# One head more of lead for the skewing transfers of a relative attention, four buffers for what they carry, and another order in SyncE's step

### What is the reference?

```python
scores = jnp.einsum('bhqd,bhkd->bhqk', Q, K) * scale
c2p = jnp.einsum('bhqd,shd->bhqs', Q, pos_key) * scale
c2p = jnp.take_along_axis(c2p, rel_pos[None, None, :, :], axis=-1)
p2c = jnp.einsum('bhkd,shd->bhks', K, pos_query) * scale
p2c = jnp.take_along_axis(p2c, p2c_pos[None, None, :, :], axis=-1)
p2c = jnp.swapaxes(p2c, -1, -2)
scores = scores + c2p + p2c
probs = jax.nn.softmax(scores, axis=-1)
ctx = jnp.einsum('bhqk,bhkd->bhqd', probs, V)
...
```

### Which lines change?

In the first attention the key side is made seven heads ahead instead of six, the correction five instead of four, and a head's arrays are loaded eight ahead instead of seven. Bands and key sides get four places in SBUF, and their writes to DRAM one semaphore for each of four places. In SyncE's step for head j the order becomes: key side j+6 written, correction j+4 written, band j+3 read, arrays of head j+8 loaded, and in every fourth step the tables of heads j+9 to j+12 and the offsets; the skewed key side j+6 is read last. Before it was: key side j+5 written, band j+2 read, correction j+3 written, head j+7 loaded, key side j+5 read. The lead-in is changed with it: one more key side and one more correction are made before the first score tile. The second attention keeps its numbers.

```diff
...
 SCORE_AHEAD, EXP_AHEAD = {0: 6, 1: 7}, {0: 4, 1: 5}
-CORR_AHEAD, KEY_AHEAD, LOAD_AHEAD = {0: 4, 1: 5}, 6, {0: 7, 1: 8}
+CORR_AHEAD, KEY_AHEAD, LOAD_AHEAD = 5, 7, 8
 E_RING = 6
...
                                 first_head(2 * (b - 4))
-                                if b < B - 1:
-                                    first_head(2 * (b - 4) + 1)
+                                first_head(2 * (b - 4) + 1)
                         write_offsets(B - 1)
                         sp.wait_ge(filled, BASE + 16 * N_FILL)
-                        sp.wait_ge(first_in, BASE + 16 * (2 * LOAD_AHEAD[0] + 4 * (UNROLL[0] // GROUP)))
+                        sp.wait_ge(first_in, BASE + 16 * (2 * LOAD_AHEAD + 4 * (UNROLL[0] // GROUP)))
                         for b in range(B):
...
                 outs = sb("outs", [128, T])
-                wide, bands = (WIN, 2) if rel else (REL, 4)
+                wide, bands = WIN if rel else REL, 4
                 corr = [sb(f"corr{i}", [128, NT, REL]) for i in range(2)]
                 band = [sb(f"band{i}", [128, NT, wide]) for i in range(bands)]
                 if rel:
                     mask = sb("mask", [128, 128], U32)
                     tab = [tabs[:, i] for i in range(unroll)]
-                    keyside = [sb(f"keyside{i}", [128, T]) for i in range(2)]
+                    keyside = [sb(f"keyside{i}", [128, T]) for i in range(4)]
                     sheared = [sb(f"sheared{i}", [128, T]) for i in range(4)]
...
                 if rel:
-                    b_written = s("b_written")
+                    b_written = [s(f"b_written{i}") for i in range(4)]
                 else:
                     e_written = [s(f"e_written{i}") for i in range(2)]
                 if rel:
-                    key_mm, key_copied, a_written = (s(n) for n in ("key_mm", "key_copied", "a_written"))
+                    key_mm, key_copied = s("key_mm"), s("key_copied")
+                    a_written = [s(f"a_written{i}") for i in range(4)]
                     sheared_in = [s(f"sheared_in{i}") for i in range(4)]
...
                         self.n = unroll * i + at
+
+                    def before(self, heads):
+
+                        return Head(self.i, self.slot - heads)
 
...
                     hold(sp, key_copied, h.n + 1)
-                    sp.dma_start(shear_a[h.slot % 4, :, SPAN:SPAN + T], keyside[h.slot % 2][:, :]).then_inc(a_written, 16)
+                    sp.dma_start(shear_a[h.slot % 4, :, SPAN:SPAN + T], keyside[h.slot % 4][:, :]).then_inc(a_written[h.slot % 4], 16)
 
                 def shear_a_read(sp, h):
 
-                    hold(sp, a_written, 16 * (h.n + 1))
+                    hold(sp, a_written[h.slot % 4], 16 * (h.use(4) + 1))
                     skew = bass.AP(shear_a.tensor, (h.slot % 4) * 128 * PITCH_A, [[PITCH_A + 1, 128], [1, T]])
...
                     dst = shear_b[h.slot % 4, :, REL:PITCH_B].rearrange("p (n c) -> p n c", n=NT)[:, :, 0:REL]
-                    sp.dma_start(dst, corr[h.slot % 2][:, :, :]).then_inc(b_written, 16)
+                    sp.dma_start(dst, corr[h.slot % 2][:, :, :]).then_inc(b_written[h.slot % 4], 16)
 
                 def shear_b_read(sp, h):
 
-                    hold(sp, b_written, 16 * (h.n + 1))
+                    hold(sp, b_written[h.slot % 4], 16 * (h.use(4) + 1))
                     skew = bass.AP(shear_b.tensor, (h.slot % 4) * 128 * PITCH_B + REL, [[PITCH_B - 1, 128], [1, NT * wide]])
-                    sp.dma_start(band[h.slot % 2][:, :, :].rearrange("p n c -> p (n c)"), skew).then_inc(band_in[h.slot % 2], 16)
+                    sp.dma_start(band[h.slot % bands][:, :, :].rearrange("p n c -> p (n c)"), skew).then_inc(band_in[h.slot % bands], 16)
 
...
                     if rel:
-                        if left > corr_ahead:
-                            shear_a_write(sp, Head(i, j + corr_ahead + 1))
-                        if left > 1:
+                        if left >= CORR_AHEAD + 1:
+                            shear_a_write(sp, Head(i, j + CORR_AHEAD + 1))
+                        if left >= CORR_AHEAD - 1:
                             hold(sp, added, 4 * (n + 1))
-                            shear_b_read(sp, Head(i, j + 2))
-                        if left > 2:
-                            shear_b_write(sp, Head(i, j + 3))
-                        if left > load_ahead - 1:
-                            hold(sp, maxed, 4 * n)
-                            head_load(sp, Head(i, j + load_ahead))
-                        if j % GROUP == 1 and left >= 10:
-                            tab_load(sp, Head(i, j + 7))
-                        if j % GROUP == GROUP - 1 and left >= 8:
+                            shear_b_write(sp, Head(i, j + CORR_AHEAD - 1))
+                        if left >= CORR_AHEAD - 2:
+                            shear_b_read(sp, Head(i, j + CORR_AHEAD - 2))
+                        if left >= LOAD_AHEAD:
                             hold(sp, maxed, 4 * (n + 1))
-                            offset_load(sp, Head(i, j + 5))
-                        if left > corr_ahead:
-                            shear_a_read(sp, Head(i, j + corr_ahead + 1))
+                            head_load(sp, Head(i, j + LOAD_AHEAD))
+                        if j % GROUP == GROUP - 1 and left >= LOAD_AHEAD + GROUP:
+                            tab_load(sp, Head(i, j + LOAD_AHEAD + 1))
+                        if j % GROUP == GROUP - 1 and left >= LOAD_AHEAD:
+                            offset_load(sp, Head(i, j + LOAD_AHEAD + 1 - GROUP))
+                        if left >= CORR_AHEAD + 1:
+                            shear_a_read(sp, Head(i, j + CORR_AHEAD + 1))
                     else:
-                        if left >= corr_ahead:
-                            edge_write(sp, Head(i, j + corr_ahead))
-                        if left >= corr_ahead - 1:
-                            hold(sp, added, 4 * (n + corr_ahead - bands))
-                            edge_read(sp, Head(i, j + corr_ahead - 1))
-                        if left >= load_ahead:
-                            if not isinstance(i, int) or n + load_ahead >= unroll:
-                                hold(sp, maxed, 4 * (n + load_ahead - unroll + 1))
-                            head_load(sp, Head(i, j + load_ahead))
+                        if left >= CORR_AHEAD:
+                            edge_write(sp, Head(i, j + CORR_AHEAD))
+                        if left >= CORR_AHEAD - 1:
+                            hold(sp, added, 4 * (n + CORR_AHEAD - bands))
+                            edge_read(sp, Head(i, j + CORR_AHEAD - 1))
+                        if left >= LOAD_AHEAD:
+                            if not isinstance(i, int) or n + LOAD_AHEAD >= unroll:
+                                hold(sp, maxed, 4 * (n + LOAD_AHEAD - unroll + 1))
+                            head_load(sp, Head(i, j + LOAD_AHEAD))
                     if weighed and j % GROUP == GROUP - 1:
...
                             edge_read(sp, Head(0, 1))
-                            for j in range(2, corr_ahead):
+                            for j in range(2, CORR_AHEAD):
                                 edge_write(sp, Head(0, j))
-                                if j + 3 < load_ahead:
+                                if j + 3 < LOAD_AHEAD:
                                     head_load(sp, Head(0, j + 3))
-                                if j < corr_ahead - 1:
+                                if j < CORR_AHEAD - 1:
                                     edge_read(sp, Head(0, j))
                         if rel:
-                            for j in range(2):
-                                shear_a_write(sp, Head(0, j))
-                                shear_a_read(sp, Head(0, j))
-                            for j in range(2):
-                                shear_b_write(sp, Head(0, j))
-                                shear_a_write(sp, Head(0, j + 2))
-                                shear_b_read(sp, Head(0, j))
-                                shear_a_read(sp, Head(0, j + 2))
+                            shear_a_write(sp, Head(0, 0))
+                            shear_a_write(sp, Head(0, 1))
+                            shear_a_read(sp, Head(0, 0))
+                            shear_a_write(sp, Head(0, 2))
+                            shear_a_read(sp, Head(0, 1))
+                            shear_a_write(sp, Head(0, 3))
+                            shear_a_read(sp, Head(0, 2))
+                            shear_a_read(sp, Head(0, 3))
+                            shear_b_write(sp, Head(0, 0))
+                            shear_a_write(sp, Head(0, 4))
+                            shear_b_write(sp, Head(0, 1))
+                            shear_a_write(sp, Head(0, 5))
+                            shear_b_read(sp, Head(0, 0))
+                            shear_a_read(sp, Head(0, 4))
                             shear_b_write(sp, Head(0, 2))
```

(51 more changed lines are left out.)

### What does the profiler show before the change?

The page is one execution under the profiler, slowest core; times in us unless marked ns, Lnnn a source line. Parts: engine busy times, 40 slices in busy tenths (PEclk is TensorE's granted clock), DMA queues, the critical chain, the costliest instruction groups (busy, mean ns, idle before and its releaser), DMA issues. The chain is left out here.

```text
span 2090.0 us, 44501 instructions
## 1 busy us (share of the span) xinstructions
PE 1741.7 (83%) x11694; PEld 1049.1 (50%) x11694; DVE 1447.2 (69%) x3484; ACT 1476.3 (71%) x2600; POOL 79.7 (4%) x102
## 2 busy tenths in 40 slices
PE   5359999889898988874760899999999994999998
PEld 3135555555555555543540555656655652545544
DVE  5348888878888888854982888889888882324422
ACT  4338888888888888863871899999999992223222
POOL 0000000000000000001530000000000000000000
PEclk8659999999999999996985899999999997999999
DMA  6758888888888888846787777777777763100100
GB/s 192 240 169 258 253 255 253 261 245 253 257 258 255 254 245 253 255 124 170 249 300 232 199 215 213 211 211 213 214 211 214 211 164 101 35 20 25 35 5 10
DMA packets 432880, 404.38 MB, mean 193 GB/s; under 512 B 38522, under 2 KB 354098, under 8 KB 432690
## 3 DMA queue, kind: packets, MB, share of 16 engines
q1 hardware_dynamic: 432817, 403.66, 66.1%
HBM read 227.09 MB, written 175.77 MB: 193 GB/s over the span
## 5 line engine op out<-in xcount | busy, mean ns | idle before, releaser
L891 ACT ACTIVATE a_prob<-bank,a_negmax 128x512 f32<-128x512 f32 x1024 | 733.5, 716 | 81.6 <-DVE a_negmax L828 79.7
L828 DVE TENSOR_REDUCE a_negmax<-bank 128x1 f32<-128x512 f32 x1024 | 699.1, 683 | 0.1
L711 PE MATMUL bank<-a_ident,a_prob 128*128 128x128 f32 x4096 | 645.1, 280 | 53.2 <-ACT a_probt L898 43.9
L898 ACT COPY a_probt<-bank 128x512 f32<-128x512 f32 x1024 | 615.7, 602 | 82.4 <-PE bank L711 69.0
L711 PEld LDWEIGHTS bank<-a_ident,a_prob 128*128 128x128 f32 x4096 | 449.9, 141 | 172.9 <-ACT a_probt L898 69.1
L820 DVE TENSOR_TENSOR bank<-bank,a_band 128x128 f32<-128x128 f32 (+3 forms) x1024 | 350.5, 342 | 123.4 <-PE bank L692 68.9
L690 PE MATMUL bank<-a_stks 74*128 74x192 bf16 (+7 forms) x1024 | 324.4, 317 | 10.0 <-ACT a_prob L891 9.8
L724 PE MATMUL bank<-a_probt,a_vs 128*32 128x512 f32 x2048 | 273.9, 609 | 15.0 <-ACT a_probt L898 15.0
L690 PEld LDWEIGHTS bank<-a_stks 74*128 74x128 bf16 (+1 forms) x1024 | 100.3, 98 | 233.2 <-ACT a_prob L891 204.6
L808 DVE COPY_PREDICATED bank<-a_mask,bank 128x128 f32<-128x128 uint32 (+1 forms) x512 | 139.3, 272 | 90.7 <-PE bank L696 90.6
L692 PE MATMUL bank<-a_stks 74*128 74x320 bf16 (+5 forms) x768 | 200.9, 262 | 0.0
(11 more groups left out here) (176 smaller groups left out, 1568.9 us busy)
## 6 DMA issues: line engine op xcount, KB each, us to landing
a_band<-shear_b SPq DMA_DIRECT2D x128, 512.0 KB, 4.3
shear_a<-a_keyside SPq DMA_DIRECT2D x128, 256.0 KB, 3.3
a_sheared<-shear_a SPq DMA_DIRECT2D x128, 256.0 KB, 3.9
shear_b<-a_corr SPq DMA_DIRECT2D x128, 256.0 KB, 4.7
shear_e<-a_corr SPq DMA_DIRECT2D x128, 256.0 KB, 2.3
a_band<-shear_e SPq DMA_DIRECT2D x128, 256.0 KB, 3.3
a_stks<-stack SPq DMA_DIRECT2D x256, 96.0 KB, 2.5
a_stks<-stack SPq DMA_DIRECT2D x384, 48.0 KB, 2.6
```

Source lines behind the costliest of these rows:

```text
L711: last = pe.transpose(turned_bank[k][:, n * 128:(n + 1) * 128], prob[h.slot % 2][:, n, k * 128:(k + 1) * 128], ident[:, :])
L828: v.tensor_reduce(negmax[h.slot % 2][:, n:n + 1], score[:, :], AX.X, ALU.max, negate=True).then_inc(maxed, 1)
L891: nc.scalar.activation(prob[h.slot % 2][:, n, :], score[:, :], ACT.Exp, bias=negmax[h.slot % 2][:, n:n + 1]).then_inc(exped, 1)
L898: nc.scalar.copy(probt[h.slot][:, k, :], turned_bank[k][:, :]).then_inc(copied, 1)
```

### How fast was the old version?

| | |
|---|---|
| median of 3 runs | 2091.17 us (2087.39 to 2093.33) |
| the profiled execution's own time | 2092.16 us |
| its span in the profile | 2090.0 us |
| TensorE matmul busy | 1741.7 us (83%) |
| VectorE busy | 1447.2 us (69%) |
| ScalarE busy | 1476.3 us (71%) |
| DMA queue 1 | 403.66 MB, 66.1% of the 16 engines' span |
| mean granted TensorE clock | 0.937 of full |

### Faster or slower?

Run time went down by 1.5%.

The changed kernel takes 2060.18 us (2059.44 to 2060.92) against 2089.73 us for the kernel before beside it: a ratio of 0.9848, 95% interval 0.9829 to 0.9866, so some 30 us less. The profiled execution's span is 2058.9 us against 2090.0.

A forecast was written before the change was run, and what follows sets the result against it. No engine is full: each head follows a fixed TensorE, VectorE, ScalarE chain, plus VectorE's 49.0 us of band waits. 2091 us less 24 us, with lead-in and work unchanged, gave 2067 us, range 2046 to 2086 us.

The forecast's parts named there:

- The read comes just in time or late; one head of lead gives some 6 us of slack, and the waits go.: First attention's band reads: two transfers fill the 9 us available; some 6 us slack removes VectorE's waits of at most 2.1 us.
- Not all of 49.0 us comes back; 0.20 us a head over 122 heads is 24 us.: VectorE's band waits: other engines partly run on; heads go from 6.15 to 5.95 us, saving 24 us.
- I put the lead-in at nothing.: Before the first score tile: one more key side and correction, but key sides wait less for places; net nothing.
- The other leads stay about as long as they are.: Transfers other than the band's read: both ends of each move by one head, so their leads hardly change.
- If the transfers merely queue longer, the waits move.: DMA engines, 86.2% busy: waits move to heads' arrays or skewed key side; 0.05 us more a head, about 2097 us.

### Why was the prediction right, and where its sum fell short?

**The cause.** The kernel became some 30 us faster because each band is read back from DRAM one head further ahead of its first use, so that VectorE no longer stops for it. Before, VectorE waited 49.0 us for bands, 43 times between 110 and 880 us; after, not once. With this one lead taken back from the changed kernel, all else kept, it took 2171.6 us instead of 2060.2 (1.037 of the kernel before beside it, instead of 0.985). With the additional places and semaphores alone in the kernel before it took 2096.07 us against 2096.19 beside it. With SyncE's old order of the band's read and the correction's write put back into the changed kernel it took 2064.07 us, 0.986 of the kernel before. The places make the lead possible, and this order is worth some 4 us by the distances between heads, not clear of noise, as long as the lead is there.

**"The read comes just in time or late; one head of lead gives some 6 us of slack, and the waits go."** The waits went, but the lead grew by less. From a band read's issue until VectorE was ready for the band (the start of its first addition, less its wait) it was 4.8 us in the mean before and 9.3 us after, over the 115 heads behind the first 13: 4.4 us more and not 6. The forecast had the read issued at about the same moment, but SyncE now reaches it later: ahead of it SyncE waits for a later correction to be copied (121.6 us, 79 times, 200 to 830 us) and issues that correction's write. With the old order put back it is not earlier either, 9.1 us, as the read then waits for its own correction's write to land (166.7 us, 84 times, 200 to 860 us). Bands also take a median of 5.0 us instead of 4.3 to land (200 to 850 us). The shortest distance from issue to use after is 8.0 us and the longest landing 6.8 us, so it was still enough. The lead in time counts, not the number of heads: the changed kernel with the read one head later reads as many heads ahead as the kernel before, but for one head in four, the one behind the additional transfers of SyncE's fourth step, VectorE was ready a median of 2.8 us after the issue instead of 4.3, and it took 75 us more. How much of the 75 us the new order makes was not parted.

**"Not all of 49.0 us comes back; 0.20 us a head over 122 heads is 24 us."** The mechanism was right and this term was too small. The undisturbed head was read rightly, 5.95 us before and after. The average head was not: the forecast divided 400 us by the 65 copies in it and had 6.15 us, but such a count is uncertain by one head, which is 0.1 us a head or 11 us in all. The first and the last of these 65 copies lie 397.08 us apart, 64 distances of 6.20 us, and 0.25 us a head over 122 heads is 30.5 us. All 115 distances give 6.22 us before and 5.96 after, and so 30 us. The distances should have been added up.

**What the forecast did not name: TensorE's clock.** Part of the 0.26 us a head is not the wait itself. Three of the distances before were 8.63, 8.88 and 8.70 us, around waits of 1.67, 1.97 and 2.10 us; heads with waits of the same lengths otherwise took 7.0, 7.4 and 7.5 us. Here are stretches of the kernel before around one of them: PE, PEld, DVE, ACT and POOL busy, granted clock, DMA share, GB/s.

```profile
464.00:466.00 2.00, 1.93 (x19) 1.53 (x18) 1.11 (x3) 1.61 (x4) 0.00 (x0) 1.00 0.89 299
466.00:468.00 2.00, 0.52 (x4) 0.24 (x3) 0.92 (x3) 0.79 (x2) 0.00 (x0) 0.93 0.98 341
468.00:470.00 2.00, 2.00 (x12) 0.78 (x12) 1.73 (x5) 1.63 (x3) 0.00 (x0) 0.50 0.81 155
470.00:472.00 2.00, 2.00 (x13) 0.83 (x10) 0.49 (x2) 0.33 (x2) 0.00 (x0) 0.72 0.97 322
472.00:474.00 2.00, 1.75 (x15) 1.20 (x13) 2.00 (x6) 1.63 (x3) 0.00 (x0) 1.00 0.81 209
```

TensorE ran out of work because VectorE stood for 1.97 us in front of the band at 467.08; it was busy 0.52 of 2 us, and then the granted clock was 0.50 of full, which is 1.2 instead of 2.4 GHz, for about 3 us. The Trainium skill, page "TensorE: Matmul & The Clock Gate", section "What's actually happening", has it that the throttled state is the default and that activity releases the throttle; the trace agrees in so far as the clock fell behind this pause and came back while TensorE worked. What parts the three heads from the others is not shown: around a longer wait, 2.05 us at 567.18, TensorE was busy 0.44 of 2 us and the granted clock stayed at 1.00. The three heads are longer than their like by 1.6, 1.5 and 1.2 us, 4 us of the 30. That is not why the forecast fell short, since two of the three lie in the 400 us from which it took its average. After, the granted clock is 1.00 from 200 to 850 us (0.99 before), and 0.93 in the run with the read a head later.

**"I put the lead-in at nothing."** Nearly right. The first key side is copied 1.6 us later and the first score tile is patched 1.4 us sooner.

**"The other leads stay about as long as they are."** Right as far as the time goes. After, TensorE waits for a head's arrays 3.8 us in all, 9 times, 0.7 us at most.

**"If the transfers merely queue longer, the waits move."** This did not come. The 16 DMA engines went from 86.2% to 88.0% busy, a band's median landing went from 4.3 to 4.9 us (300 to 700 us), and the lead took it.

**What the forecast did not see.** The bands were late mostly once in four heads, where SyncE issues the offsets, outputs and values, five more transfers, between two band reads: 40 of the 50 us of waits behind the first 13 heads fall on them. Between 500 and 620 us the read is then issued 6.9 to 8.0 us after the one before it instead of 5.2 to 6.3, and lands after 5.0 to 5.8 us. Without the three offsets' transfers the waits fell from 42.9 to 12.9 us (200 to 850 us) and the first attention ended 28 us sooner. With the five extras moved behind the next band's read the kernel took 2118.93 us against 2096.19: the delay moved on to the next read. One more head of lead covers it where it falls. The Trainium skill, page "DMA: Bandwidth & Descriptors", section "Anatomy of one DMA — SWDGE (gpsimd) path", says that a wait on a semaphore is sat out on the issuing sequencer before the transfer is handed over. The trace agrees: in the kernel before SyncE stood 88.8 us (200 to 860 us) for corrections' writes to land, ahead of band reads, and all that stood behind them in its step waited too. How much of the late read's delay is issue and how much is the sharing of the DMA engines with the outputs and values was not parted: a run without those two was not made.

### What carries over to other kernels?

Where one queue issues every transfer in a fixed order, look for waits that come with a period, and find the step whose additional transfers cause them. Moving them together to another place may only move the late one; an additional place and one more step of lead covered it here. Ask what the transfer that gets the lead will stand behind in the queue: one head, 5.95 us, gave 4.4 us here. Size such a gain from the undisturbed step against an average taken from the first to the last of many steps, and not from a count in a window; that average holds what the clock costs as well.

### What did the hardware show that was not expected?

A phase whose code was not touched became slower. In the kernel before without the offsets' transfers of the first attention, the second attention took 587.4 instead of 568.8 us from the same code. Its instruction transfers between 1150 and 1680 us (packets, MB, share) were

```profile
q14 instruction: 47, 0.39, 0.2%
```

where the kernel before has

```profile
q14 instruction: 7, 0.06, 0.0%
```

and VectorE waited there 20.4 us for bands (1140 to 1690 us), where the kernel before has 0.8 us, 2 times:

```profile
DVE bank L818 <- DMA a_band<-shear_e: 20.4, 13, 2.5
```

Between 1250 and 1340 us SyncE's issues lie more than 3 us apart twice (1259.57 to 1262.85 and 1314.89 to 1318.64), one turn of its loop of 12 heads from each other. The reading that fits, that SyncE's loop came to lie so that part of its code is loaded anew in every turn, was not tested by moving the code. The Trainium skill, page "Advanced Engine Details and Errata", section "ISA Cache", gives an engine other than TensorE two lines of 16 KB for its instructions; no run here shows the size of a line. Compare such a run by the phase that was changed, not only by its total.
